# Attention groups in pairs: one projection of keys and values for two groups, queries per group

## Chip, cores and metric

One core of a Trainium2 chip (trn2) runs the whole program. The metric is the device time of one execution in microseconds; lower is better. TensorE does the matmuls and transposes into PSUM, VectorE (DVE), ScalarE (ACT) and GpSimd (POOL) do the element work, and SyncE (SP) issues nearly all DMAs. Each engine works through its own queue in order; semaphores order them against each other.

## The reference, cut

A gated transformer block over x of shape (4, 256, 256), four batches of 256 tokens with 256 features, and a context ctx of the same shape. First attention: the normed x is quantized to fp8 by four scales and projected to queries q and qx (16 heads of 128, in 8 groups of two), keys and values of x (8 groups of 128); the context is projected, unquantized, to keys and values (kx, vx) of the same 8 groups. Both query sets are normed over their 128 features, keys too; then

```python
scores = einsum('bsghd,btgd->bghst', q, k) / sqrt(128)
p = softmax(scores)
y = einsum('bghst,btgd->bsghd', p, v)      # once with k, v of x, once with kx, vx
# both y, quantized, times wproj, summed over all groups: the attention output
x1 = x + tanh(g_xattn) * attention(x, ctx)
x2 = x1 + tanh(g_ffn) * moe(norm(x1))      # 64 experts, 6 per token, 64 slots each, plus a shared one
```

## The kernel before

**Stages.** A prologue loads x and the context, norms x, quantizes it (quant_y on ScalarE, quant on VectorE, quant_sub on GpSimd) into xq, and turns the first weights. Then attention, fully unrolled. Then routing, and 32 pairs of experts in a loop. The change is in the prologue and in attention.

**Order of attention.** Group by group (g = 0 to 7), in each group batch by batch (b = 0 to 3): 32 steps. The pipeline has a lag of two: while step s is projected, step s-1 has its scores, softmax and transposed probabilities, and step s-2 its second product with v and its output projection. `body` on each engine writes this order out by hand, `steps` gives each step, `at(0)`, `at(1)`, `at(2)` are the steps at that lag.

**One step on TensorE** (L1487 on), with its names: `project(s, 0)` for the first 128 tokens, `fill_pT` r=3 of step s-2, TX (transposes of the normed qx and one query block, `fill_T`), scores 0 and 1, `fill_pv` of the cross half of s-2, scores 2, `project(s, 1)` for the other 128 tokens, `fill_pT` 0 and 1, scores 3, the output projection `fill_op` of s-2, `fill_pv` of the self half of s-1, TQ (transposes of q), `fill_pT` 2, TK (transposes of both keys).

**Projection.** `project` (L1356) has, per 128 tokens, 4 matmuls each for q (256 columns), k (128), v (128), qx (256), each as two feature chunks times two parts of the weights (the rounded weight, "hi", and its rest, "lo"), and 6 of 256 columns for the context's kx and vx. The moving operand is the weight, the stationary one xq or ctxT, all F32R. Result: both banks of proj_ps, q|k|v and qx|kx|vx. After it: `squares` (ScalarE, q and k blocks), `evac_v` (ScalarE), `sums` (VectorE), `rstd_of` (GpSimd, a power of -0.5 for 6 sums), `scaled` (VectorE, out of proj_ps into qk_tok, in 768 columns). Only then may the next `project` write proj_ps.

**After the turn.** ScalarE evacuates the transposes (`evac_Tq`, `evac_Tk`), rounds them (`qk_hi`), VectorE subtracts (`qk_lo`, L1031, SBUF from SBUF). Scores go through `maxes` (negmax, VectorE), `exps` (ScalarE), `recip` (VectorE), `p_norm` (GpSimd), `fill_pT`, `evac_pT` (VectorE), `fill_pv`. Then `y_of` (ScalarE, L758), `magic` (VectorE, three small operations, L1051 to L1057) and `round_cat` (GpSimd, an addition L532 and a subtraction L535 into catq) round y to fp8 values, for the self half (ty = 0) and the cross half (ty = 1). `fill_op` (L1442) needs catq of both halves. `add_acc` (VectorE, L1067) adds its result to acc; in VectorE's queue it stands ahead of `scaled` of the second 128 tokens, which TQ needs.

**Banks.** TX, TQ, TK, Vx, Vs, O and the weight transposes share two PSUM banks, aux_ps, in strict turns. Each fill waits until the fill two before it is drained (`pe_free`).

**Weights.** Per group, six DMAs bring q, k, v, qx, kx, vx rows into w_raw; four fills W0 to W3 centre or turn them (`fill_w`; q, k and kx rows are centred by a plain F32 matmul, which the trace shows as two instructions), `w_hi` (ScalarE) and `w_lo` (VectorE) drain them into wT, which is kept for two groups. wproj's fills are WP0 and WP1, drained by `wp_hi` and `wp_lo`. WEIGHTS_AT puts W0 in step 0, W1 in 1, WP0 and WP1 in 2, W2 and W3 in 3 of each group.

Of the kernel before, what the change touches and what calls it, by code (L numbers as in the profile page):

```python
# [5 lines left out]
def flamingo_kernel(nc: bass.Bass, t: dict, out: bass.AP):  # L6
# [26 lines left out]
    RING = 4  # L33
    XW = H + E + 2
# [9 lines left out]
    with ctx:  # L44
# [3 lines left out]
        def sem(name):  # L48
# [25 lines left out]
        sq = sb("sq", [P, 6 * D])  # L74
# [4 lines left out]
        smooth_g = sb("smooth_g", [P, 2, 4])  # L79
# [127 lines left out]
        smooth_ready = sem("smooth_ready")  # L207
# [6 lines left out]
        qk_hi_ready = {x: sem(f"qk_hi_ready_{x}") for x in ("TQ", "TK", "TX")}  # L214
        qk_lo_ready = {x: sem(f"qk_lo_ready_{x}") for x in ("TQ", "TK", "TX")}
# [62 lines left out]
        PRO = [f"w{i}" for i in range(4)]  # L278
        W_LOADS = 16 * 6

        WEIGHTS_AT = {"W0": 0, "W1": 1, "W2": 3, "W3": 3, "WP0": 2, "WP1": 2}

        LAG = {"TX": 1, "Vx": 2, "O": 2, "Vs": 1, "TQ": 0, "TK": 0}

        class Fill:

            def __init__(self, fills_before, drains_before, i):
                self.bank, self.filled, self.free = i % 2, fills_before + (i + 1), drains_before + i // 2  # L290
# [1408 lines left out]
```

## Time and profile before

| | us |
|---|---|
| median of 3 runs | 825.51 |
| lowest, highest | 823.78, 828.97 |
| the profiled execution | 825.61 |
| its span | 823.8 |

In the page, busy time of PE is modelled per instruction and overlaps, so rates are better taken from starts: where a line begins in the timeline and where the next begins. PEclk is the clock granted to TensorE as a share of 2.4 GHz. In the 40 slices of the span (20.6 us each) PE is busy 9 tenths and more from slice 5 to 30, which is attention's steady part; slices 1 to 3 are the prologue, 31 to 34 the end of attention with routing, and the rest the experts. DMA is busy at the two ends only.

### The profile page before, as it was taken

To read this page: it belongs to the slowest core of one execution; us is meant where nothing else is said; L and a number is where in the kernel's file an instruction comes from. 1 tells how busy PE (TensorE), PEld (TensorE's weight loads), DVE (VectorE), ACT (ScalarE), POOL (GpSimd) and SP (SyncE) were. 2 spreads that over 40 slices of the span, in tenths; PEclk is the share of its full clock that TensorE was granted. 3 is DMA by queue.
4 is the path that set the end of the run, shared out by engine and by line. 5 is a ranking of instruction groups with operands and counts; after the bars stand their busy time and mean duration, and the time that the engine had idled before them with its cause. 6 is when DMAs were issued, how large, how long until landed. Compare 5 with 4: busy or idle time off the path is not lost.

```text
span 823.8 us, 16353 instructions
## 1 busy us (share of the span) xinstructions
PE 760.4 (92%) x5307; PEld 630.2 (76%) x5307; DVE 621.7 (75%) x1330; ACT 475.7 (58%) x1266; POOL 459.4 (56%) x592
## 2 busy tenths in 40 slices
PE   3649999999999999999999999999987786999996
PEld 3548888888888888888888888887874554777775
DVE  7897888788888878888888888887887692444454
ACT  3646766777767677776767777666763231222221
POOL 3455766667676666667676666766665313222220
PEclk9758999999999999999999999999998796999999
DMA  6500010010001001000100100000000013666661
GB/s 198 154 26 1 27 52 2 27 53 2 1 27 52 1 28 52 2 1 28 52 1 27 53 2 11 16 2 0 2 1 0 21 46 106 190 186 189 190 198 52
DMA packets 44738, 42.81 MB, mean 52 GB/s; under 512 B 3973, under 2 KB 43642, under 8 KB 44666
## 3 DMA queue, kind: packets, MB, share of 16 engines
q1 hardware_dynamic: 43130, 36.62, 14.9%
q0 software_dynamic: 1536, 5.28, 2.3%
q8 instruction: 39, 0.64, 0.3%
q14 instruction: 33, 0.27, 0.1%
HBM read 39.52 MB, written 2.37 MB: 51 GB/s over the span
## 4 chain that ended last, share of the span: by engine, by line
PE 84%; DVE 8%; ACT 2%; SPq 2%; issue 1%; POOL 1%; DMA 1%; DVEq 0%; POOLq 0%; ACTq 0%
PE proj_ps L1372 14%; PE aux_ps L1427 13%; PE s_ps L1409 11%; PE out_ps L1633 8%; PE aux_ps L1442 8%; PE pT_ps L1418 6%; PE aux_ps L1391 6%; PE proj_ps L1379 5%; PE work_ps L1625 3%; PE aux_ps L1337 3%; PE work_ps L1647 2%; PE work_ps L1615 1%; DVE firsts L1241 1%; DVE rank L1243 1%; PE aux_ps L1455 1%
## 5 line engine op out<-in xcount | busy, mean ns | idle before, releaser
L745 ACT ACTIVATE p_sb<-s_ps,negmax 128x256 f32<-128x256 f32 x256 | 118.6, 473 | 54.2 <-DVE negmax L1035 53.4
L525 POOL TENSOR_SCALAR p_sb<-p_sb,rsum 128x256 f32<-128x256 f32 x256 | 121.1, 489 | 51.0 <-DVE rsum L1040 49.3
L1372 PE MATMUL proj_ps<-wT,xq 128*128 128x128 f32 (+1 forms) x1024 | 136.6, 287 | 4.8 <-issue 4.6
L1372 PEld LDWEIGHTS proj_ps<-wT,xq 128*128 128x128 f32 x1024 | 125.7, 195 | 7.6 <-issue 5.4
L1046 DVE COPY pT_sb<-pT_ps 128x512 f32<-128x512 f32 x128 | 87.6, 685 | 55.2 <-PE pT_ps L1418 54.4
L1427 PE MATMUL aux_ps<-pT_sb,v_sb 128*128 128x512 f32 x256 | 122.4, 600 | 2.7 <-DVE pT_sb L1046 2.7
L1409 PE MATMUL s_ps<-kT,qT 128*128 128x256 f32 x768 | 117.3, 296 | 7.1 <-DVE kT L1031 6.8
L532 POOL TENSOR_TENSOR y_bf<-y_bf,mg_bf 128x512 bf16<-128x512 bf16 x64 | 86.2, 1347 | 65.1 <-DVE mg_bf L1057 65.1
L1409 PEld LDWEIGHTS s_ps<-kT,qT 128*128 128x128 f32 x768 | 99.2, 193 | 10.8 <-DVE kT L1031 7.2
L702 ACT ACTIVATE sq<-proj_ps 128x768 f32<-128x768 f32 x64 | 52.0, 812 | 82.0 <-PE proj_ps L1379 82.0
L517 POOL TENSOR_TENSOR rstd<-var,minus_half 128x6 f32<-128x6 f32 x64 | 85.8, 1340 | 5.5 <-POOL var L513 0.4
L535 POOL TENSOR_TENSOR catq<-y_bf,mg_bf 128x512 fp32r<-128x512 bf16 x64 | 84.8, 1325 | 5.0
L1035 DVE TENSOR_REDUCE negmax<-s_ps 128x2 f32<-128x512 f32 x128 | 85.2, 680 | 2.0 <-PE s_ps L1409 1.8
L758 ACT ACTIVATE y_bf<-aux_ps,smooth_g 128x256 bf16<-128x256 f32 x128 | 54.0, 478 | 37.8 <-issue 37.3
L1633 PE MATMUL out_ps<-eo,onehot 128*128 128x256 f32 x512 | 73.3, 295 | 0.6 <-ACT eo L869 0.6
L1442 PE MATMUL aux_ps<-wpT,catq 128*128 128x256 f32 x512 | 68.9, 289 | 4.7 <-POOL catq L535 4.7
L1633 PEld LDWEIGHTS out_ps<-eo,onehot 128*128 128x128 f32 x512 | 65.4, 191 | 9.9 <-issue 8.6
L1418 PE MATMUL pT_ps<-ident,p_sb 128*128 128x128 f32 x512 | 71.8, 273 | 0.5 <-POOL p_sb L525 0.5
L1391 PEld LDWEIGHTS aux_ps<-ident,qk_tok 128*128 128x128 f32 x384 | 42.5, 142 | 37.9 <-DVE qk_tok L1021 32.0
L1427 PEld LDWEIGHTS aux_ps<-pT_sb,v_sb 128*128 128x128 f32 x256 | 44.7, 193 | 34.9 <-issue 34.9
L623 POOL DMA_INDIRECT gx<-rows_dram,idx_cur x32 | 32.5, 1017 | 66.0 <-DVE w_slot L1257 56.1
L1442 PEld LDWEIGHTS aux_ps<-wpT,catq 128*128 128x128 f32 x512 | 65.0, 195 | 5.5 <-issue 5.0
(163 smaller groups left out, 1386.5 us busy)
## 6 DMA issues: line engine op xcount, KB each, us to landing
w_up<-in_L_ffn_gate_up_proj SPq DMA_DIRECT2D x32, 384.0 KB, 3.5
w_down<-in_L_ffn_down_proj SPq DMA_DIRECT2D x32, 192.0 KB, 3.4
wp_raw<-in_L_xattn_wproj SPq DMA_DIRECT2D x16, 256.0 KB, 2.9
w_raw<-in_L_xattn_wq SPq DMA_DIRECT2D x8, 256.0 KB, 2.6
w_raw<-in_L_xattn_wqx SPq DMA_DIRECT2D x8, 256.0 KB, 3.6
w_raw<-in_L_xattn_w_kv_x SPq DMA_DIRECT2D x16, 128.0 KB, 3.5
rows_dram<-xs SPq DMA_DIRECT2D x1, 1288.0 KB
x_sb<-in_x SPq DMA_DIRECT2D x4, 256.0 KB, 3.4
```

What stands on the lines that cost most here:

```text
L517: nc.gpsimd.tensor_tensor(rstd[:, tt, :], var6[:, tt, :], minus_half[:, 0:6], ALU.pow).then_inc(rstd_ready, 1)
L525: ins = nc.gpsimd.tensor_scalar(p_sb[:, r, st, :], p_sb[:, r, st, :], rsum[:, r, st:st + 1], 1.0, ALU.mult, ALU.mult)
L532: nc.gpsimd.tensor_tensor(yc_bf[:, ty, :], yc_bf[:, ty, :], mg_bf[:, ty, :], ALU.add).then_inc(catq_ready, 1)
L745: ins = nc.scalar.activation(p_sb[:, r, st, :], s_ps[:, r % 2, st, :], ACT.Exp, bias=negmax[:, r, st:st + 1], accum_out=psum_row[:, r, st: ...
L1046: nc.vector.tensor_copy(pT_sb[:, r // 2, r % 2, :, :], pT_ps[:, r % 2, :, :]).then_inc(pT_ready, 1)
L1372: nc.tensor.matmul(dst, xq[:, s.b, ty, c, tt * P:(tt + 1) * P], wT[:, s.gpar, part, c, bank * 512 + at:bank * 512 + at + width], start=(c ...
L1391: ins = nc.tensor.transpose(aux_ps[:, f.bank, a * SEQ + tt * P:a * SEQ + (tt + 1) * P], qk_tok[:, tt, blk * D:(blk + 1) * D], ident[:, :])
L1409: ins = nc.tensor.matmul(s_ps[:, k % 2, st, :], qT[:, a, ty, h, st * P:(st + 1) * P], kT[:, b, ty, :], start=(i == 0), stop=(i == 2))
L1418: ins = nc.tensor.transpose(pT_ps[:, r % 2, tt, st * P:(st + 1) * P], p_sb[:, r, st, tt * P:(tt + 1) * P], ident[:, :])
L1427: ins = nc.tensor.matmul(aux_ps[:, f.bank, :], v_sb[:, s.b, tt, ty, :], pT_sb[:, ty, :, tt, :], start=(tt == 0), stop=(tt == TPB - 1))
L1442: ins = nc.tensor.matmul(aux_ps[:, f.bank, tt * H:(tt + 1) * H], catq[:, s.par, blk, tt * P:(tt + 1) * P], wpT[:, part, blk, :], start=(bl ...
L1633: ins = nc.tensor.matmul(out_ps[:, n, :], onehot[:, u % 2, n * P:(n + 1) * P], eo[:, part, :], start=False, stop=False, skip_group_check=True)
```

## The change

Attention runs batch by batch over pairs of groups: for pair j (groups 2j and 2j+1) and batch b, the keys and values of both groups are projected together and then each group has a sub-step of its own. There are 32 sub-steps `Sub(a)`: n = a // 2 counts pair and batch (NU = 16), gi = a % 2 is the group in the pair.

- `project_kv(n, t)` does 128 tokens: k and v of x for both groups, 4 matmuls of 256 columns each, and kx, vx of both groups in 6 of 512. It stands at the head of an iteration: even iterations i have (n = i/2, t = 1), odd ones ((i+1)/2, 0). The very first, (0, 0), stands ahead of the loop.
- `project_q(s)` does q and qx of one group for both 128-token tiles, 16 matmuls of 256 columns, where `project(s, 1)` stood. `squares_q`, `sums`, `rstd_q` (8 sums) and `scaled_q` follow in one go with 1,024 columns; those of kv have 512 and 4 sums.
- TK is split into TKs (at the place after `fill_pT` 1 and the weight slot 3, before scores 3) and TKx (the end), in even iterations only, each for both groups. `evac_Tk` and `k_hi` for TKs stand ahead of exps 2 on ScalarE, `qk_lo` ahead of `add_acc` on VectorE; for TKx they stand at the head of the next iteration, as TK did.
- Weights: wkvT (one copy for the pair) and wqT (two, by group); fills KV (four per pair, two blocks of four centred) and WQ (two per group, all centred). `weight_fills` puts WQ of group 2j+1 in iteration 0 of eight, WP of 2j in 1, WP of 2j+1 in 3 (slots 1 and 2: behind TX, behind Vx), all four KV of the next pair in 6 (slots 1, 2, 2, 3) and WQ of 2j+2 in 7 (slots 2, 3).
- wpT has two copies. The copies smooth_g go: `y_of` reads rvec. v_sb becomes a ring of 5. k_tok and q_tok take the place of qk_tok.
- Prologue: wq of group 0 is loaded into the expert buffer, ahead of the scalars; gate and shared weights go through w_raw and are loaded late; expert pairs 2 and 3 are loaded once all queries are normed. Ahead of the loop stand `project_kv(0, 0)`, two WQ fills, `quant(1)`. In iteration 0, `quant(2)` stands between sums and `scaled_kv` of (0, 1), and `quant(3)` between sums and `scaled_q` of sub-step 0; on GpSimd `quant_sub(2)` is ahead of `rstd_q`, `quant_sub(3)` behind it.

The core of the diff (semaphore arithmetic, names, the loads and the pieces just told in words are left out):

```diff
-        wT = sb("wT", [P, 2, 2, HC, 8 * P], F32R)
-        wpT = sb("wpT", [P, 2, NTYPE * HPG, H], F32R)
+        wkvT = sb("wkvT", [P, 2, HC, NTYPE, 4 * P], F32R)
+        wqT = sb("wqT", [P, 2, 2, HC, 4 * P], F32R)
+        wpT = sb("wpT", [P, 2, 2, NTYPE * HPG, H], F32R)
...
+        def weight_fills(i, slot):
+            j, at = i // 8, i % 8
+            nxt = j + 1 < G // 2
+            if at == 6 and nxt:
+                return [("KV", c, x, j + 1) for c, x in {1: KV_ORDER[0:1], 2: KV_ORDER[1:3], 3: KV_ORDER[3:4]}[slot]]
+            if at == 7 and nxt:
+                return {2: [("WQ", 0, 2 * j + 2)], 3: [("WQ", 1, 2 * j + 2)]}.get(slot, [])
+            if j < G // 2 and at in (0, 1, 3) and slot < 3:
+                return [{0: ("WQ", slot - 1, 2 * j + 1), 1: ("WP", slot - 1, 2 * j), 3: ("WP", slot - 1, 2 * j + 1)}[at]]
+            return []
...
-                for ty, bank, at, width in ((0, 0, 0, 256), (1, 0, 256, 128), (2, 0, 384, 128), (3, 1, 0, 256)):
-                    dst = proj_ps[:, bank, at:at + width]
+            def project_kv(n, t):
+                j, b = n // NB, n % NB
+                seq = kv_seq(n, t)
...
+                wait(pe, qk_normed, seq)
+                wait(pe, v_ready, 2 * n + t)
+                for ty in range(2):
                     for c in range(HC):
                         for part in range(2):
-                            nc.tensor.matmul(dst, xq[:, s.b, ty, c, tt * P:(tt + 1) * P],
-                                             wT[:, s.gpar, part, c, bank * 512 + at:bank * 512 + at + width],
+                            nc.tensor.matmul(proj_ps[:, 0, ty * 256:(ty + 1) * 256],
+                                             xq[:, b, 1 + ty, c, t * P:(t + 1) * P],
+                                             wkvT[:, part, c, 0, ty * 256:(ty + 1) * 256],
                                              start=(c == 0 and part == 0), stop=(c == HC - 1 and part == 1))
...
-                    ins = nc.tensor.matmul(proj_ps[:, 1, 256:512], ctxT[:, a, c, tok], wT[:, s.gpar, w, c, 768:1024],
+                    ins = nc.tensor.matmul(proj_ps[:, 1, :], ctxT[:, a, c, tok], wkvT[:, w, c, 1, :],
                                            start=(i == 0), stop=(i == len(terms) - 1))
...
+            def project_q(s):
+                seq = q_seq(s.a)
...
+                wait(pe, qk_normed, seq)
+                wait(pe, v_ready, min(s.a + 2, 2 * NU))
+                for t in range(TPB):
+                    for x in range(2):
+                        for c in range(HC):
+                            for part in range(2):
+                                ins = nc.tensor.matmul(proj_ps[:, t, x * 256:(x + 1) * 256],
+                                                       xq[:, s.b, 3 * x, c, t * P:(t + 1) * P],
+                                                       wqT[:, s.gi, part, c, x * 256:(x + 1) * 256],
+                                                       start=(c == 0 and part == 0), stop=(c == HC - 1 and part == 1))
...
+            for i in range(NSUB + MAXLAG):
+                s0, s1, s2, kv = sub(i), sub(i - 1), sub(i - 2), kv_at(i)
+                if kv:
+                    project_kv(*kv)
+                if s2:
+                    fill_pT(s2, 3)
+                if s1:
+                    fill_Tq(s1, 1)
+                fill_weights(i, 1)
+                if s1:
+                    scores(s1, 0)
+                    scores(s1, 1)
+                if s2:
+                    fill_pv(s2, 1)
+                fill_weights(i, 2)
+                if s1:
+                    scores(s1, 2)
+                if s0:
+                    project_q(s0)
+                if s1:
+                    fill_pT(s1, 0)
+                    fill_pT(s1, 1)
+                fill_weights(i, 3)
+                if s0 and s0.gi == 0:
+                    fill_Tk(s0.n, 0)
+                if s1:
+                    scores(s1, 3)
...
+                if s2:
+                    fill_op(s2)
+                if s1:
+                    fill_pv(s1, 0)
+                if s0:
+                    fill_Tq(s0, 0)
+                if s1:
+                    fill_pT(s1, 2)
+                if s0 and s0.gi == 0:
+                    fill_Tk(s0.n, 1)
```

## Rows read from the trace of the kernel before

**Rows 1.** The page, part 1: busy us, share and instructions of each engine.

```profile
PE 760.4 (92%) x5307; PEld 630.2 (76%) x5307; DVE 621.7 (75%) x1330; ACT 475.7 (58%) x1266; POOL 459.4 (56%) x592
```

**Rows 2.** Windows: us, busy PE, PEld, DVE, ACT, POOL (instructions); clock, DMA share, GB/s.

```profile
28.00:66.00 38.00, 21.67 (x114) 20.22 (x114) 33.01 (x42) 23.19 (x57) 18.58 (x10) 0.68 0.16 45
...
100.00:200.00 100.00, 100.00 (x722) 85.69 (x721) 83.37 (x170) 70.27 (x193) 67.92 (x91) 1.00 0.09 28
```

**Rows 3.** Groups by line and form, TensorE: narrow projection matmuls, count, busy us, mean ns.

```profile
L1372 PE MATMUL proj_ps<-wT,xq 128*128 128x128 f32 x512 | 66.0, 273 | 0.0
```

**Rows 4.** Timeline of TensorE, two steps of groups 3 and 4: start, length, line.

```profile
290.51 2.09 PE L1372 MATMUL proj_ps<-wT,xq 128*128 128x256 f32 x16
...
360.61 0.66 PE L1391 MATMUL aux_ps<-ident,qk_tok 128*128 128x128 f32 x4
...
362.06 2.09 PE L1372 MATMUL proj_ps<-wT,xq 128*128 128x256 f32 x16
...
365.15 0.60 PE L1391 MATMUL aux_ps<-ident,qk_tok 128*128 128x128 f32 x4
...
370.40 2.11 PE L1372 MATMUL proj_ps<-wT,xq 128*128 128x256 f32 x16
372.35 0.89 PE L1379 MATMUL proj_ps<-wT,ctxT 128*128 128x256 f32 x6
373.07 1.04 PE L1418 MATMUL pT_ps<-ident,p_sb 128*128 128x128 f32 x8
373.86 0.96 PE L1409 MATMUL s_ps<-kT,qT 128*128 128x256 f32 x6
374.66 2.06 PE L1442 MATMUL aux_ps<-wpT,catq 128*128 128x256 f32 x16
376.55 1.88 PE L1427 MATMUL aux_ps<-pT_sb,v_sb 128*128 128x512 f32 x4
378.42 0.66 PE L1391 MATMUL aux_ps<-ident,qk_tok 128*128 128x128 f32 x4
```

**Rows 5.** Timeline of ScalarE in the same step.

```profile
368.54 0.22 ACT L745 ACTIVATION_READ_ACCUMULATOR p_sb<-s_ps,negmax 128x1 f32 x1
368.86 0.47 ACT L745 ACTIVATE p_sb<-s_ps,negmax 128x256 f32<-128x256 f32 x1
...
369.77 0.84 ACT L758 ACTIVATE y_bf<-aux_ps,smooth_g 128x256 bf16<-128x256 f32 x2
```

**Rows 6.** Timeline of GpSimd and VectorE in the same step.

```profile
363.37 1.54 POOL L532 TENSOR_TENSOR y_bf<-y_bf,mg_bf 128x512 bf16<-128x512 bf16 x1 [1.61 <-DVE mg_bf L1057]
...
373.17 1.16 POOL L535 TENSOR_TENSOR catq<-y_bf,mg_bf 128x512 fp32r<-128x512 bf16 x1
...
375.74 1.33 POOL L517 TENSOR_TENSOR rstd<-var,minus_half 128x6 f32<-128x6 f32 x1
...
370.64 0.30 DVE L1051 TENSOR_SCALAR y_bf<-y_bf 128x512 bf16<-128x512 bf16 x1 [0.22 <-ACT y_bf L758]
...
376.75 0.69 DVE L1067 TENSOR_TENSOR acc<-aux_ps,acc 128x512 f32<-128x512 f32 x1 [0.30 <-PE aux_ps L1442]
...
377.43 0.94 DVE L1021 TENSOR_TENSOR qk_tok<-proj_ps,rstd 128x768 f32<-128x768 f32 x1
```

**Rows 7.** Groups by line and form, ScalarE: copies of 256 and 512 columns, mean ns.

```profile
L707 ACT ACTIVATE v_sb<-proj_ps 128x256 f32<-128x256 f32 x64 | 24.7, 385 | 0.0
...
L696 ACT ACTIVATE wpT<-aux_ps 128x512 fp32r<-128x512 f32 x16 | 9.6, 603 | 0.0
```

**Rows 8.** Timeline of the prologue, all engines.

```profile
17.39 0.62 DVE L944 TENSOR_SCALAR wscale<-vec,scal 128x2 f32<-128x2 f32 x4 [1.57 <-DMA scal<-in_g_ffn]
...
56.43 4.43 POOL L501 TENSOR_TENSOR xq<-v_sb,y_bf 128x2048 fp32r<-128x2048 bf16 x1 [3.34 <-DVE v_sb L956]
...
56.87 4.54 DVE L1031 TENSOR_TENSOR kT<-qk_f,kT 128x512 fp32r<-128x512 f32 x1
...
61.46 2.93 PE L1409 MATMUL s_ps<-kT,qT 128*128 128x256 f32 x12 [4.45 <-DVE kT L1031]
```

More of the change, by code:

```diff
@@ L362, in wait, with __init__ @@
+        FILL_AT = {name: i for i, name in enumerate(all_fills())}
+        class Fill:
+            def __init__(self, *name):
+                i = FILL_AT[name]
+                self.bank, self.filled, self.free, self.drained = i % 2, i + 1, i // 2, i // 2 + 1
         def wait(eng, s, value):
@@ L463, in _ @@
+            sp.wait_ge(qk_normed, 2 * NSUB)
+            for u in range(2, RING):
+                load_pair(u, u)
             sp.wait_ge(f_const_ready, 1)
@@ L1015, in scaled, with weights_lo, sums @@
-            def scaled(s, tt):
-                dve.wait_ge(rstd_ready, s.n * 2 + (tt + 1))
-                dve.wait_ge(v_ready, s.n * 2 + (tt + 1))
-                if s.before():
-                    dve.wait_ge(aux_filled, s.before().fill("TX").filled)
+            def weights_lo(i, slot):
+                for kind, a, *at in weight_fills(i, slot):
+                    {"KV": kv_lo, "WQ": wq_lo, "WP": wp_lo}[kind](a, *at)
+            def sums(seq, w):
+                dve.wait_ge(sq_ready, seq + 1)
+                nc.vector.tensor_reduce(ss[:, w - 4:2 * w - 4], sq[:, 0:w * D].rearrange("p (a d) -> p a d", d=D), AX.X,
+                                        ALU.add).then_inc(ss_ready, 1)
@@ L1393, in fill_T, with fill_Tk @@
+            def fill_Tk(n, ty):
+                f = Fill("TKx" if ty else "TKs", n)
+                pe.wait_ge(qk_normed, kv_seq(n, 1) + 1)
+                pe_free(f)
+                for gi in range(2):
+                    for t in range(TPB):
+                        at = (2 * ty + gi) * D
+                        ins = nc.tensor.transpose(aux_ps[:, f.bank, gi * SEQ + t * P:gi * SEQ + (t + 1) * P],
+                                                  k_tok[:, t, at:at + D], ident[:, :])
                 ins.then_inc(aux_filled, 1)
@@ L1401, in scores @@
                 ty, h = k // 2, k % 2
-                for name in ("TK", "TX" if ty else "TQ"):
-                    pe.wait_ge(qk_lo_ready[name], s.n + 1)
-                if s.first and k < 2:
+                pe.wait_ge(qk_lo_ready["TKx" if ty else "TKs"], s.n + 1)
+                pe.wait_ge(qk_lo_ready["TX" if ty else "TQ"], s.a + 1)
+                if s.a == 0 and k < 2:
                     pe.wait_ge(yT_ready, 3 + k)
```

983 lines of the change are left out of this document (488 added, 495 removed).

## Prediction

> **What bounds the kernel now.** I read the page first: TensorE is busy 92% of the span, VectorE 75% [rows 1]. The windows say where: from 100 to 200 us it is busy all the time at full clock, VectorE 83%, ScalarE 70%, GpSimd 68% [rows 2]. So attention's steady steps are paced by TensorE, and each other engine has room only on average.
>
> Prices come from the timeline of one step [rows 4]. The 16 projection matmuls from 370.40 to 372.35 take 1.95 us, 0.122 each; the six of L1379 take 0.72, 0.120 each; the 16 of L1442 1.89, 0.118 each. L1379 and L1442 are 256 columns wide [rows 4], L1372 has 512 of its 1,024 matmuls at 128 columns [rows 3]. With its eight wide ones at 0.118 to 0.12, its eight narrow ones still cost 0.12 or more: a matmul costs the same at 128 and at 256 columns. The step comes round every (362.06 - 290.51) / 4 = 17.89 us [rows 4]. Weight transposes take part of it: a group has 28 instructions of 128 columns for w (a centred block is two) and 8 for wp; at the 0.1 us of the eight from 373.07 to 373.86 [rows 4] that is 3.5 us per group, 0.88 per step. So 17.01 us is the bare step, 34.0 two of them.
>
> TensorE is full, but just. The output projection starts at 374.66 and catq was finished at 373.17 + 1.16 = 374.33: 0.33 to spare. After it comes add_acc at 376.75, then `scaled` from 377.43 to 378.37, and the TQ transposes start at 378.42, the moment it has ended [rows 4, 5, 6]. That chain (output projection, add_acc, scaled, TQ) has nothing to spare.
>
> **Removed.** Per pair of groups and batch, 88 projection matmuls become 60: k and v go from 32 of 128 columns to 16 of 256, the context product from 24 of 256 to 12 of 512, and q stays at 32 of 256. For 512 columns the trace has no F32R row. Below, two 256s less one fixed cost (0.22); above, the F32 rows of L1427, four in 1.87 us, 0.47 each [rows 4]. I take 0.24, twice the 256, which it is nearest in kind. Then a pair costs 48 x 0.12 + 12 x 0.24 = 8.64 us where it cost 88 x 0.12 = 10.56. 1.92 us x 16 pairs = 30.7 us less work for TensorE.
>
> The Trainium skill, "TensorE: Matmul & The Clock Gate", section "Back-to-back issue gap", has an isolated gap of columns / 2.4 + 2.5 ns: about 56 ns for 128 columns and 109 for 256. By it the merge streams the same 18,432 columns per pair and saves next to nothing. The 0.12 us of the narrow matmuls here speaks against that.
>
> **Beside it, at nothing.** ScalarE: evac_v comes half as often at 512 columns (a copy of 512 takes 0.60, of 256 0.385 [rows 7], so 64 x 0.385 - 32 x 0.60 = 5.4 us less), and the four k evacuations of a pair become two; it is an engine with gaps. Squares, sums and `scaled` keep their elements and count. The 16 copies of smooth_g go. The loads keep their bytes and have an iteration or more of time. TensorE's work covers all this; without cover it would be a gain, not a loss.
>
> **What is moved, and what is late next.** project_q now does both token tiles, so scaled_q has 1,024 columns: from 0.69 at 512 and 0.94 at 768 [rows 6] it takes 1.21, 0.27 more, all on the chain without slack. Its rstd took 1.33 for 6 columns at 375.74 [rows 6] and takes at most 8/6 of it, 1.77, for 8. Before, it was ready at 377.07, 6.67 after project; project is 0.74 shorter, squares and sums 0.22 + 0.27 longer, rstd 0.44: 6.86 after project_q starts at the latest. add_acc frees VectorE at about 7.0 (below: 4.3 + 1.89 + 0.2 + 0.68). So it hides by 0.1 us or more; uncovered, each 0.1 costs 3 us over the kernel.
>
> The catq chain is the one I expect to pace the step. Walk it from TQ:
> - TQ to the issue of the TX transposes is 365.15 - 360.61 = 4.54 us [rows 4]. project_kv is 2.40 instead of 2.66, and small waits ahead of TK go: 4.15, and 3.75 in the iteration that has no TKx.
> - TX to y_of is 369.77 - 365.15 = 4.62 [rows 4, 5]. In it lay wp_hi (0.60 for 512 columns [rows 7], some of it under its neighbour); evac_v is 0.21 longer; exps at 368.86 waited 0.2 for negmax [rows 5], which comes earlier now. 4.1.
> - y_of to magic 0.87, magic to the end of catq 374.33 - 370.64 = 3.69, to TensorE 0.05 [rows 5, 6].
> - output projection to TQ is 378.42 - 374.66 = 3.76 [rows 4], plus the 0.27: 4.03.
>
> Sum 16.9 and 16.5; the unrounded terms give 33.3 for a pair. TensorE's own work is 34.0 - 1.92 = 32.1, with the few small waits of before still in it. It would start the output projection 3.5 to 3.9 us after project_q and gets catq after 4.3, so it waits 0.4 to 0.8 there. **34.0 against 33.3: of 1.92 us per pair only 0.7 arrive.**
>
> **Weight transposes.** Their work is the same, 7.0 us per eight iterations. Those behind Vx (iterations 0, 1, 3, 6 and 7) lie ahead of TensorE's new gap and eat it, 0.35 to 0.4 in four of them and the 0.78 of an odd iteration in the last, less a part in 6: about 1.9 us are absorbed. A fill ahead of exps takes ScalarE about 0.2 longer than TensorE (0.53 against 0.35 for wp), twice: 0.4. In iteration 6 all four KV fills come together. The banks alternate, so the second behind Vx needs the bank that y_of drains, and y_of stands behind the first fill's kv_hi and both exps: about 1.25 us late. The output projection needs the bank of the fourth, which kv_lo drains behind sums and evac_pT: about 1.1 late. That takes the place of the 0.4 for catq, so some 2.05 reach TQ. Eight iterations: 4 x 33.3 + 7.0 - 1.9 + 0.4 + 2.05 = 140.75 against 8 x 17.89 = 143.1. 2.35 less per eight, over iterations 2 to 31 8.8 us; the last eight have no KV fill and no stall, 2 more: **10.8 us less.** If nothing waited it would be 30 x 0.96 = 29, if catq comes 0.4 us later per step, none.
>
> **Prologue.** Everything ahead of the first projection flows from wscale at 17.39, which waits for the scalars' DMA [rows 8]. 3 MB of x, context and weights land ahead of them by then, so the 0.5 MB of wq that now go first are 2 us or more; fewer pieces in kv_hi and kv_lo give 0.9 back. Then the order costs: q's projection waits for scaled_kv(0,1), which stands behind quant(2); scaled_q behind quant(3) (3.3 us); and rstd_q behind quant_sub(2). TensorE is mostly idle here and its granted clock is 0.68 on average from 28 to 66 us [rows 2], near its lower level of 1.2 GHz for much of it, so I price project_kv at 4.5 us and project_q at 3.9 there. Walking the four queues so, I get the TQ transposes at 62 and the first scores at about 69.7, with one wp fill ahead; they start at 61.46 now [rows 8]. Some of the 8.2 is weight work done early. **7.4 us more.** Bounds: 3 (the lock below no longer hits k's subtraction) and 11 (it hits once more).
>
> A lock is seen here: kT's subtraction of 512 columns, started at 56.87, took 4.54 us where an addition of that size takes 0.69 [rows 6], and ended with GpSimd's quant_sub, which ran from 56.43 for 4.43 [rows 8]. The Trainium skill, "SBUF — State Buffer", says the pair of ports shared by VectorE and GpSimd is an exclusive lock for the whole instruction. The trace agrees by that row. In the new order k's subtraction starts just before quant_sub(3).
>
> **Tail and experts.** Unchanged work; loads of pairs 2 and 3 come once all queries are normed, long before use. 0, give or take 1.
>
> **Sum.** The profiled execution took 825.61 us (span 823.8 and 1.8 around it), the median of the runs is 825.51, so no correction. 825.6 - 10.8 + 7.4 = 822.2, say 822.
>
> **Rivals.**
> - TensorE stays the bound (0.25). For it: it is 100% busy in steady state and the others average 83% at most [rows 2]. Against: the two chains above. The step falls by 0.96 less 0.1, 26 us over 30 iterations, the prologue takes 3: about 802.
> - The catq chain gets longer (0.19). GpSimd's add there takes 1.16 us at 373.17 but its sister for the self half 1.54 at 363.37 [rows 6], with VectorE subtracting from SBUF meanwhile. If the new order puts such work (TKs) under the cross half too, both adds lose 0.35, 0.7 per step: 30 x 0.7 = 21, 843. It decides from 0.4 us per step on, where the time passes 833.8.
> - Narrow matmuls cost half and nothing is saved (0.03): then TensorE has no relief, the step stays 17.89 plus the 0.27 of scaled_q, 8 us over 30, and the prologue takes 7: about 841. The page of TensorE named above gives this one. The 512-column matmul at 0.47 instead of 0.24 would add 1.4 us per step, over 40 us, and belongs here too.
> - Forecast, 812 to 831: 0.53.
>
> **Numbers.** About 1% (8.3 us) is what a measurement can tell from no change. The forecast's own range is 812 to 831; about 0.15 of its 0.53 lies under 817.3. Faster: 0.25 + 0.15 = 0.40. Slower: most of the slow rivals, 0.19. Same: 0.41. The range 799 to 838 leaves the outer part of the fast rival (0.08) and of the slow ones (0.12) out.
>
> **What would show it.** Projection matmuls 0.12 each and 0.24 at 512: the price. In a steady step, the output projection waiting 0.4 to 0.8 us for catq, and TQ about 0.4 for scaled_q: the pacing. In iteration 6, waits of a KV fill and of the output projection for drained banks. First scores near 70 us. TensorE's busy share under 100% between 100 and 600. It would be wrong if TensorE shows no gaps there (then near 802), if the adds of GpSimd are all near 1.5 us, or if the first scores come by 64 us.

## The result and the profile after

| | before | after |
|---|---|---|
| median of 20 runs, us | 826.04 | 822.19 |
| lowest | 823.78 | 819.44 |
| the profiled execution | 825.61 | 820.62 |
| its span | 823.8 | 818.8 |

The ratio is 0.9952, with a 95% interval from 0.9942 to 0.9962: 0.5% faster, within the 1% that the prediction called no change. 822 was forecast. One of the 20 executions of the changed kernel took 3932 us; it counts in the median, but not in the ratio.

The page of the changed kernel, part 1, answers to [rows 1]; the chain of waits that ended last, part 4, stands beside it.

```profile
PE 724.2 (88%) x4859; PEld 586.4 (72%) x4859; DVE 607.0 (74%) x1290; ACT 464.3 (57%) x1178; POOL 455.8 (56%) x592
...
PE 50%; DVE 19%; ACT 12%; issue 9%; POOL 7%; SPq 2%; DMA 1%; DVEq 0%; ACTq 0%; POOLq 0%
```

TensorE has 448 matmuls less and 36 us less busy time, and the span is 5 us shorter. It holds half of the last chain, where it held 84% before. The windows, in the columns of [rows 2]:

```profile
28.00:66.00 38.00, 21.51 (x120) 18.82 (x119) 24.69 (x43) 24.11 (x55) 19.76 (x10) 0.78 0.28 87
100.00:200.00 100.00, 95.24 (x654) 79.98 (x654) 82.06 (x161) 69.81 (x177) 66.80 (x91) 1.00 0.09 27
```

In steady state TensorE was busy all the time; now it is idle for 5% of it. The prologue's clock is higher on average than it was, 0.78 for 0.68. The view of waits (engine, line, what it waited for: us in total, times, longest) names two places:

```profile
PE aux_ps L1471 <- DVE q_tok L1083: 15.3, 32, 6.6
PE aux_ps L1534 <- POOL catq L551: 15.0, 23, 2.8
```

The same two before, 6.3 and 4.7 us in two waits each:

```profile
PE aux_ps L1391 <- DVE qk_tok L1021: 6.3, 2, 6.1
PE aux_ps L1442 <- POOL catq L535: 4.7, 2, 2.8
```

The timeline of TensorE, iteration 12 and the next output projection, answers to [rows 4]:

```profile
255.49 1.19 PE L1433 MATMUL proj_ps<-wkvT,xq 128*128 128x256 f32 x8
256.52 1.57 PE L1442 MATMUL proj_ps<-wkvT,ctxT 128*128 128x512 f32 x6
...
262.66 2.08 PE L1457 MATMUL proj_ps<-wqT,xq 128*128 128x256 f32 x16
267.10 2.14 PE L1534 MATMUL aux_ps<-wpT,catq 128*128 128x256 f32 x16 [0.34 <-POOL catq L551]
269.09 1.88 PE L1520 MATMUL aux_ps<-pT_sb,v_sb 128*128 128x512 f32 x4
271.23 0.66 PE L1471 MATMUL aux_ps<-ident,q_tok 128*128 128x128 f32 x4 [0.26 <-DVE q_tok L1083]
...
284.33 2.14 PE L1534 MATMUL aux_ps<-wpT,catq 128*128 128x256 f32 x16 [0.75 <-POOL catq L551]
```

and GpSimd, which writes catq there until 266.96:

```profile
265.80 1.16 POOL L551 TENSOR_TENSOR catq<-y_bf,mg_bf 128x512 fp32r<-128x512 bf16 x1
```

L1433 and L1442 are project_kv, L1457 project_q, L1534 is the output projection, L1520 the second product with v, L1471 with q_tok the TQ transposes. From the scores ahead of it, at 265.81, to the output projection it is 1.29 us where it was 0.80 [rows 4], so 0.5 are lost (0.9 in the next iteration, where the wait shown is 0.75). From there to TQ it is 4.13 where it was 3.76: nearly 0.4 lost.

Where the 5 us of span between the two profiled executions come from (the medians are 3.9 apart) is read at one landmark, the output projections. For the kernel before (L1442) in iterations 2, 10, 18, 26 and 31:

```profile
88.45 1.82 PE L1442 MATMUL aux_ps<-wpT,catq 128*128 128x256 f32 x14
231.56 1.70 PE L1442 MATMUL aux_ps<-wpT,catq 128*128 128x256 f32 x13
...
517.73 2.06 PE L1442 MATMUL aux_ps<-wpT,catq 128*128 128x256 f32 x16
...
606.36 2.12 PE L1442 MATMUL aux_ps<-wpT,catq 128*128 128x256 f32 x16
```

and for the kernel after:

```profile
90.78 2.15 PE L1534 MATMUL aux_ps<-wpT,catq 128*128 128x256 f32 x16 [0.34 <-POOL catq L551]
232.92 2.15 PE L1534 MATMUL aux_ps<-wpT,catq 128*128 128x256 f32 x16 [0.35 <-POOL catq L551]
...
517.19 2.15 PE L1534 MATMUL aux_ps<-wpT,catq 128*128 128x256 f32 x16 [0.35 <-POOL catq L551]
...
601.82 2.14 PE L1534 MATMUL aux_ps<-wpT,catq 128*128 128x256 f32 x16 [0.75 <-POOL catq L551]
```

Up to iteration 2 the new kernel loses 2.33. From there to iteration 31 it takes 511.04 against 517.91, 6.87 less: 0.96 in each of three periods of eight iterations (142.14 against 143.11) and 4.0 in the last five, which have no key/value fills. What follows is 0.46 shorter: 2.33 - 6.87 - 0.46 = -5.0. In the other profiled executions, in either order, that last stretch lasts 215.4 to 217.9 us, once 220.6, so 0.46 there says nothing.

### The profile page after: what moved, and what is told of

The parts are those of the page before. It is cut to its first block, busy times and chain, and to the rows that moved or that the text cites. A ratio compares the mean times of both kernels' runs of the same rounds, so it can differ in the third digit from the quotient of the medians.

```text
span 818.8 us, 15329 instructions
## 1 busy us (share of the span) xinstructions
PE 724.2 (88%) x4859; PEld 586.4 (72%) x4859; DVE 607.0 (74%) x1290; ACT 464.3 (57%) x1178; POOL 455.8 (56%) x592
## 4 chain that ended last, share of the span: by engine, by line
PE 50%; DVE 19%; ACT 12%; issue 9%; POOL 7%; SPq 2%; DMA 1%; DVEq 0%; ACTq 0%; POOLq 0%
PE out_ps L1717 8%; PE aux_ps L1534 8%; PE proj_ps L1442 5%; ACT p_sb L792 5%; DVE q_tok L1083 4%; PE aux_ps L1471 4%; PE pT_ps L1510 4%; PE proj_ps L1433 4%; PE work_ps L1709 3%; POOL y_bf L548 3%; POOL catq L551 3%; PE work_ps L1731 2%; PE s_ps L1501 2%; ACT y_bf L806 2%; PE proj_ps L1457 2%
## 5 line engine op out<-in xcount | busy, mean ns | idle before, releaser
L541 POOL TENSOR_SCALAR p_sb<-p_sb,psum_row 128x256 f32<-128x256 f32 x256 | 121.1, 488 | 78.9 <-DVE psum_row L1102 78.8
L1520 PE MATMUL aux_ps<-pT_sb,v_sb 128*128 128x512 f32 x256 | 121.2, 595 | 3.5 <-DVE pT_sb L1108 3.5
L1501 PE MATMUL s_ps<-kT,qT 128*128 128x256 f32 x768 | 115.1, 292 | 6.0 <-DVE qT L1093 3.8
L526 POOL TENSOR_TENSOR rstd<-var,minus_half 128x8 f32<-128x8 f32 (+1 forms) x64 | 86.6, 1352 | 5.5 <-POOL var L522 0.4
L1534 PE MATMUL aux_ps<-wpT,catq 128*128 128x256 f32 x512 | 70.9, 293 | 17.7 <-POOL catq L551 15.0
L806 ACT ACTIVATE y_bf<-aux_ps,rvec 128x256 bf16<-128x256 f32 x128 | 53.9, 478 | 51.0 <-PE aux_ps L1520 51.0
L551 POOL TENSOR_TENSOR catq<-y_bf,mg_bf 128x512 fp32r<-128x512 bf16 x64 | 79.7, 1245 | 5.0
L1534 PEld LDWEIGHTS aux_ps<-wpT,catq 128*128 128x128 f32 x512 | 65.4, 197 | 22.3 <-issue 16.9
L1457 PE MATMUL proj_ps<-wqT,xq 128*128 128x256 f32 x512 | 67.8, 286 | 5.5 <-DVE k_tok L1072 5.5
L1520 PEld LDWEIGHTS aux_ps<-pT_sb,v_sb 128*128 128x128 f32 x256 | 44.4, 191 | 35.2 <-issue 35.2
L1457 PEld LDWEIGHTS proj_ps<-wqT,xq 128*128 128x128 f32 x512 | 64.3, 193 | 5.7 <-DVE wqT L1025 5.7
L1063 DVE TENSOR_REDUCE ss<-sq 128x8 f32<-128x1024 f32 (+1 forms) x64 | 60.5, 945 | 9.3 <-ACT sq L727 5.0
L1510 PEld LDWEIGHTS pT_ps<-ident,p_sb 128*128 128x128 f32 x512 | 59.4, 140 | 5.9 <-POOL p_sb L541 1.8
```

The source lines that it names most:

```text
L526: nc.gpsimd.tensor_tensor(rstd[:, at], var8[:, at], minus_half[:, 0:w], ALU.pow).then_inc(rstd_ready, 1)
L541: ins = nc.gpsimd.tensor_scalar(p_sb[:, r, st, :], p_sb[:, r, st, :], rsum[:, r, st:st + 1], 1.0, ALU.mult, ALU.mult)
L551: nc.gpsimd.tensor_tensor(catq[:, s.gi, ty * HPG:(ty + 1) * HPG, :].rearrange("p a b -> p (a b)"), yc_bf[:, ty, :], mg_bf[:, ty, :], ALU.s ...
L1457: ins = nc.tensor.matmul(proj_ps[:, t, x * 256:(x + 1) * 256], xq[:, s.b, 3 * x, c, t * P:(t + 1) * P], wqT[:, s.gi, part, c, x * 256:(x + ...
L1501: ins = nc.tensor.matmul(s_ps[:, k % 2, st, :], qT[:, a, ty, h, st * P:(st + 1) * P], kT[:, b, ty, s.gi, :], start=(i == 0), stop=(i == 2))
L1510: ins = nc.tensor.transpose(pT_ps[:, r % 2, tt, st * P:(st + 1) * P], p_sb[:, r, st, tt * P:(tt + 1) * P], ident[:, :])
```

## The experiments

The theory: the 29 us taken from TensorE are real, and TensorE hands nearly all of them back as waits for catq and scaled_q, in the fills of iteration 6 and in the prologue. The table has all twelve runs. "Eight" is the period of eight iterations from iteration 2 to 10, us; the last two columns are TensorE's waits for catq and for scaled_q (before: `scaled`) in us, by the view of waits.

| run | median us | ratio to before (95%) | eight | catq | q |
|---|---|---|---|---|---|
| before | 825.9 to 826.6 | | 143.11 | 4.7 | 6.3 |
| after | 822.19 | 0.9952 (0.9942 to 0.9962) | 142.14 | 15.0 | 15.3 |
| a1_round_on_dve | 816.25 | 0.9885 (0.9862 to 0.9907) | 141.65 | 2.1 | 23.9 |
| a2_round_on_dve_before | 823.87 | 0.9977 (0.9963 to 0.9992) | 142.81 | 2.7 | 6.3 |
| b1_split_v | 834.22 | 1.0102 (1.0080 to 1.0124) | 145.36 | 14.4 | 15.2 |
| b2_split_q | 827.36 | 1.0011 (0.9997 to 1.0026) | 143.38 | 5.7 | 15.3 |
| c_kv_fills_early | 823.63 | 0.9973 (0.9956 to 0.9991) | 142.64 | 13.7 | 15.2 |
| d_prologue_order | 822.65 | 0.9955 (0.9939 to 0.9970) | 142.18 | 14.7 | 14.0 |
| f_all_three | 818.71 | 0.9902 (0.9878 to 0.9926) | 142.27 | 2.1 | 23.0 |
| h_before_less_lo | 820.52 | 0.9927 (0.9902 to 0.9952) | 141.17 | 7.6 | 7.3 |
| g_no_round_add | 809.62 | 0.9807 (0.9784 to 0.9831) | 139.67 | 1.6 | 20.0 |
| ha_before_less_lo_round | 811.10 | 0.9823 (0.9801 to 0.9844) | 139.78 | 2.9 | 8.4 |
| k_keep_busy | 817.16 | 0.9897 (0.9877 to 0.9917) | 142.14 | 14.3 | 10.2 |
| a1k_best | 813.97 | 0.9853 (0.9831 to 0.9876) | 141.67 | 2.4 | 18.7 |

**An addition of GpSimd's moved.** In the changed kernel (round_cat and magic; the waits' counts follow):

```diff
-   nc.gpsimd.tensor_tensor(yc_bf[:, ty, :], yc_bf[:, ty, :], mg_bf[:, ty, :], ALU.add)
+   if ty == 0:
+       nc.gpsimd.tensor_tensor(yc_bf[:, ty, :], yc_bf[:, ty, :], mg_bf[:, ty, :], ALU.add)
    ...
+   if ty == 1:                                    # at the end of magic
+       nc.vector.tensor_tensor(yc_bf[:, ty, :], yc_bf[:, ty, :], mg_bf[:, ty, :], ALU.add)
```

> The changed kernel, with the first of the two additions of round_cat for type 1 (1.16 us on GpSimd) made by VectorE at the end of magic, at about 0.4 us. Theory (the relief of TensorE is turned into waits for catq): catq is ready some 0.75 us sooner in each iteration, the output projection's waits for catq (15.0 us in 23) nearly go, and the rest of the step follows until scaled_q sets the pace: 8 to 14 us less than the changed kernel's 822, about 811. Rival (scaled_q, whose 0.26 us wait stands in front of the transposes TQ in each iteration, holds the step by itself; the wait for catq only moves): within 2 us of 822. Rival (VectorE is what is short): slower by up to 32 x 0.4.

816.25, 6 us less than the changed kernel: short of the 8 to 14, beyond the rivals' 2. The timeline of this run, the iteration that answers to the one above:

```profile
265.29 1.16 POOL L552 TENSOR_TENSOR catq<-y_bf,mg_bf 128x512 fp32r<-128x512 bf16 x1 [1.02 <-DVE y_bf L1125]
266.32 1.21 DVE L1064 TENSOR_REDUCE ss<-sq 128x8 f32<-128x1024 f32 x1
266.86 2.07 PE L1539 MATMUL aux_ps<-wpT,catq 128*128 128x256 f32 x16
268.02 1.65 POOL L526 TENSOR_TENSOR rstd<-var,minus_half 128x8 f32<-128x8 f32 x1
269.24 0.69 DVE L1136 TENSOR_TENSOR acc<-aux_ps,acc 128x512 f32<-128x512 f32 x1
269.92 1.21 DVE L1084 TENSOR_TENSOR q_tok<-proj_ps,rstd 128x1024 f32<-128x1024 f32 x1
271.18 0.66 PE L1476 MATMUL aux_ps<-ident,q_tok 128*128 128x128 f32 x4 [0.52 <-DVE q_tok L1084]
```

catq is there at 266.45 and the output projection no longer waits for it (in every second iteration some 0.13 us are left). TQ waits longer instead, 0.52 for 0.26: add_acc ends at 269.93, rstd at 269.67, and scaled_q takes 1.21 after both. Over the kernel the waits for catq fall by 12.9 us and those for scaled_q rise by 8.6. (The two profiled executions are only 3.2 us apart; this one fell at the top of its five runs.)

> The same edit in the kernel before, whose catq has some 0.3 us of slack ahead of the output projection. Theory: within 2 us of 826. Rival (round_cat on GpSimd held the kernel before as well, so that the gain belongs to the edit and not to what the change left behind): 8 to 14 us less.

In the kernel before the same edit brings 2.4 us, not much outside the theory's 2, and nothing like the rival's 8 to 14. catq was hardly a bound there: from iteration 2 to 31 it is 1.0 us.

**The addition left out.** To part GpSimd's chain from VectorE's 0.42 us: as above, without the two lines for VectorE.

> The changed kernel with the addition of round_cat for type 1 left out altogether (nothing in its place, so catq of the image-context half is wrong by the rounding and the output is not the reference's). It takes 1.16 us out of the catq chain and puts nothing on VectorE. Theory (once catq is early, the step is held by add_acc and scaled_q, which run one after the other between the output projection and TQ, not by GpSimd): the 15 us of waits for catq go, the waits of TQ for scaled_q rise to some 22, and the time is that of the run with the addition on VectorE, 816, or up to 3 us less for the 0.42 us that VectorE does not spend. Rival (the catq chain is still first): 808 or less, as 0.4 us more per iteration than in that run would arrive.

809.62: 12.6 less than the changed kernel, 6.6 less than with the addition on VectorE. My bound of 3 us for VectorE's share was too low; the time lies between the theory's 813 and the rival's 808. The eight shows where: 139.67 against 141.65, 2.0 for eight additions of 0.42. Four iterations gain 0.34 to 0.45 each, one 0.2, and the three whose weight fills hold the step at most 0.11. In iterations 12 and 13 together, 33.46 us with the addition on VectorE and 32.67 without it, 0.67 of the 0.79 lie between the output projection and TQ, 0.14 ahead of the output projection. With the addition on VectorE the sums started at 266.32, the squares being ready at 266.08, and add_acc ended after rstd. So once catq is early, it is mostly VectorE's own queue up to scaled_q that holds the step, and only a rest of it the catq chain.

**The same relief in the old order.** In project of the kernel before, the low part of the k and v weights is dropped:

```diff
+   parts = 1 if width == 128 else 2
    for c in range(HC):
-       for part in range(2):
+       for part in range(parts):
```

> The kernel before with the low parts of the key and value weights of the self side left out of project: 8 of its matmuls in each of the 32 steps, about 29 us of TensorE at 0.11 to 0.12 each, as much as the change takes away, with the old order of everything else (the output is then not the reference's: those products are missing). Theory (the chain through magic and round_cat paces any order once TensorE is relieved): the waits for catq rise here as well and 10 to 18 us of 29 arrive, 808 to 816. Rival (the relief is lost only to what the change adds: its wider statistics, its fills, its prologue): 26 to 30 us arrive, 796 to 800.

820.52: 6 of 29 us arrive, fewer than even the theory had. The same step in both kernels, TensorE's timeline. Before:

```profile
393.01 2.05 PE L1442 MATMUL aux_ps<-wpT,catq 128*128 128x256 f32 x16
...
401.32 0.60 PE L1391 MATMUL aux_ps<-ident,qk_tok 128*128 128x128 f32 x4
401.68 1.70 PE L1409 MATMUL s_ps<-kT,qT 128*128 128x256 f32 x12
...
409.93 0.96 PE L1409 MATMUL s_ps<-kT,qT 128*128 128x256 f32 x6
410.76 0.48 PE L1442 MATMUL aux_ps<-wpT,catq 128*128 128x256 f32 x2
```

With eight matmuls fewer:

```profile
388.80 2.05 PE L1443 MATMUL aux_ps<-wpT,catq 128*128 128x256 f32 x16
...
396.65 0.60 PE L1392 MATMUL aux_ps<-ident,qk_tok 128*128 128x128 f32 x4
397.46 1.69 PE L1410 MATMUL s_ps<-kT,qT 128*128 128x256 f32 x12 [0.21 <-DVE kT L1031]
...
405.25 0.96 PE L1410 MATMUL s_ps<-kT,qT 128*128 128x256 f32 x6
406.53 1.66 PE L1443 MATMUL aux_ps<-wpT,catq 128*128 128x256 f32 x12 [0.32 <-POOL catq L535]
```

17.75 us against 17.73 from one output projection to the next. The gap ahead of the scores grew from 0.36 to 0.81 and the one ahead of the output projection from 0.83 to 1.28: 0.90 together, all of the 0.91 that the eight matmuls took. In its other steps a part arrives, 0.2 to 0.4 each; from iteration 2 to 31 it is 6.4 us. So the loss is no price of the pairing alone; the old order meets it too.

> The kernel before with the same 8 matmuls per step left out as in the run with the low parts missing (the output lacks those products), and with the addition of round_cat for type 1 on VectorE. Theory (in the old order too the chain to catq is what meets a relieved TensorE, with the low part of kT behind it): the 7.6 us of waits for catq go, and 4 to 8 us less than that run's 820.5, about 814. Rival (the waits for kT's low part, 11.8 us, hold the old order by themselves): within 2 us of 820.5.

811.10, 9.4 less than the run before it, more than the 4 to 8 expected, and the rival is out: 12.9 us of waits for kT's low part are still there. But not all of it is attention. From iteration 2 to 31 the four profiled executions take 517.91 (before), 511.55 (relief), 516.94 (edit) and 505.22 (both): the relief alone is worth 6.4, the edit alone 1.0, both 12.7. So the edit is worth 6.3 on the relieved kernel, within the 4 to 8. The rest of the 9.4 lies mostly behind attention, where the run with the relief alone spent 3.1 us more than the kernel before, some of it at a lower granted clock in routing (0.66 from 644 to 654 us, where the kernel before has 0.83 in the matching stretch). The two are limits in series.

**Four matmuls more, in two places.** The value half of project_kv, and one block of project_q, in two halves of 128 columns:

```diff
-   for ty in range(2):                             # project_kv: 256 columns each
+   for ty, at, width in ((0, 0, 256), (1, 256, 128), (1, 384, 128)):
```

```diff
-   for x in range(2):                              # project_q: 256 columns each
+   for x, at, width in ((0, 0, 256), (1, 256, 256)) if t else ((0, 0, 128), (0, 128, 128), (1, 256, 256)):
```

> The changed kernel with the value half of project_kv in two 128-column halves: 4 more matmuls per call, ahead of TX and of the chain that leads to catq. Theory: each costs 0.12 us as at 256 columns, and nothing hides them there: +0.48 in each of 32 calls, +15 us, to 837. Price rival (a 128-column matmul costs half of one of 256): no more than +2. Rival (TensorE has slack all over the step): +2 to +5.

834.22, 12.0 more. From the start of L1433 to that of L1442 it is 1.41 us (260.97 to 262.38) where it was 1.03: 0.38 for four more matmuls, and 32 x 0.38 = 12.2. With the four left at 256 columns at 0.129, the eight narrow ones cost 0.11 each. The price rival is out, and ahead of TX each 0.1 us is paid in full.

> The changed kernel with one query block of project_q in two 128-column halves: the same 4 matmuls per iteration, but in the stretch between Q and the output projection, where TensorE waits for catq. Theory: they fill the wait of 0.34 to 0.75 us, and only delay squares_q, so +2 to +6 us. Rival (wherever TensorE's work stands it is on the path): +15 us, as in the run with the value half split.

827.36, 5.2 more, as expected. The waits for catq fell from 15.0 to 5.7 and took the work up. From one output projection to the next, iterations 4 and 5 last 33.82 together (before the split 33.81), but iterations 6, 7 and 8, in which fills stand in the gap, lose 0.41 each: 1.24 per eight, 3.7 over the three that have such fills. The last five iterations lose nothing. The rest lies ahead of iteration 2, where the two profiled executions are 4.0 apart, in part by the clock: project_kv(0, 1) took 3.91 us for 2.42.

**The fills of iteration 6.**

```diff
-   {1: KV_ORDER[0:1], 2: KV_ORDER[1:3], 3: KV_ORDER[3:4]}[slot]
+   {1: KV_ORDER[0:2], 2: KV_ORDER[2:3], 3: KV_ORDER[3:4]}[slot]
```

> The changed kernel with two of iteration 6's key/value weight fills in slot 1 and one in slot 2 (it has one and two). Theory: the 0.94 us in which the third fill waits for y_of to empty the bank of Vx goes in each of the three such iterations, and perhaps part of the 0.88 us that the output projection waits there for kv_lo: 2 to 5 us less than the changed kernel's 822. Rival (iteration 6 is held by VectorE's and ScalarE's emptying of four banks, wherever the fills stand): within 1 us.

823.63, 1.4 more, against the theory and with the rival at best. Its timeline in iteration 6:

```profile
294.10 0.68 PE L1380 MATMUL aux_ps<-center,w_raw 128*128 128x128 f32 x4 [0.30 <-ACT qk_f L755]
297.28 1.99 PE L1520 MATMUL aux_ps<-pT_sb,v_sb 128*128 128x512 f32 x4 [0.85 <-DVE wkvT L1011]
306.10 2.18 PE L1534 MATMUL aux_ps<-wpT,catq 128*128 128x256 f32 x16 [0.88 <-DVE wkvT L1014]
```

The wait of 0.94 for y_of is gone; 0.30 for TX's bank and 0.85 for kv_lo, now in front of Vx, took its place. Two banks in turn are emptied no faster by filling them sooner.

**The prologue's order.** The scalars' loads go right behind load_kv(0, 0), and in iteration 0

```diff
-   quant(3)                                        # behind sums of q
    scaled_q(s0)
+   quant(3)
```

> The changed kernel with the scalars' DMAs issued right behind load_kv(0, 0), and with quant(3) behind scaled_q of iteration 0 on VectorE. Theory (the prologue's 4.6 us later first scores are an order of DMAs and of VectorE's queue): wscale comes back at 17.4, and scaled_q of iteration 0 starts when rstd is there, 1 us sooner: first scores 2.5 to 3.5 us sooner, near 63, and 2 to 3.5 us less than 822. Rival (the prologue waits for the chain project_kv, project_kv, project_q, which is longer by one link than the old one and runs at half clock): at most 1 us.

wscale came at 17.43 and the first scores at 64.13 instead of 66.02, 1.9 sooner where 2.5 to 3.5 were expected. But at the context product of iteration 2 (L1442 in this kernel) it is 0.8 behind (80.98 against 80.20), and the median is that of the changed kernel: the rival's number, though not for the rival's reason. Three rows of its timeline tell what took the gain:

```profile
60.75 4.48 POOL L509 TENSOR_TENSOR xq<-v_sb,y_bf 128x2048 fp32r<-128x2048 bf16 x1 [4.66 <-DVE v_sb L990]
61.44 4.35 DVE L1093 TENSOR_TENSOR kT<-qk_f,kT 128x512 fp32r<-128x512 f32 x1 [0.16 <-ACT kT L786]
...
69.69 3.49 PE L1457 MATMUL proj_ps<-wqT,xq 128*128 128x256 f32 x16
```

kT's subtraction, 0.69 otherwise, ran into quant_sub, which occupied GpSimd from 60.75 to 65.23. The scores of the other half then waited 2.63 us (1.47 in the changed kernel), and TensorE, having stood idle, did project_q in 3.49 us where the changed kernel's took 2.13: its granted clock averages 0.83 from 70 to 80 us, where the changed kernel has 1.00, the level of 2.4 GHz. That the port pair of VectorE and GpSimd is held by one of them for a whole instruction is what the Trainium skill says, "SBUF — State Buffer", section "SBUF: two separate sides"; the row agrees, 4.35 for 0.69.

> The edits of three runs together in the changed kernel: the addition on VectorE, the fills one slot earlier, the prologue's order. If they remove waits of separate places, the gains add: 6 + 3 + 2.5, about 811. If the addition on VectorE takes what the others give (VectorE is the next to be short): 814 to 816.

818.71, above both. The expectation was written before the single runs had shown that two of the three edits bring nothing. What they measured, 5.9 less, 1.4 more and 0.5 more, does add up, to 818.2: the fills cost 0.6 per eight (0.5 alone), and the prologue's gain was lost again. It is 2.5 slower than the moved addition by itself.

**TensorE kept busy.** The clock seen there led to the last edit; keep_busy(n) transposes ident n times into pT_ps, whose content nobody reads any more:

```diff
+   if i == 0: keep_busy(40)
    project_q(s0)
    ...
    fill_Tk(s0.n, 0)
+   if i == 0: keep_busy(50)
```

> The changed kernel with 40 transposes of the identity into an unused bank ahead of project_q of iteration 0 and 50 more behind TKs of iteration 0, in the two stretches in which TensorE waits (5.5 and 6.6 us). Theory (the prologue pays for its waits twice: TensorE, idle, is granted half the clock afterwards): the granted clock of 50 to 60 us rises from 0.50 to near 1, project_q of iteration 0 takes 1.9 us where it took 3.6, the first scores come 2 us sooner, and the time is 2 to 3 us less than 822. Rival (the waiting is of VectorE and GpSimd, whose clock does not change, and the transposes only get in the way): within 1 us, or up to 2 slower.

817.16, 5.0 us less in the medians, at the price of 90 useless instructions; 2 to 3 were expected. The window from 50 to 60 us, first of the changed kernel with a granted clock of 0.50 (1.2 GHz), then of this one with 1.00 (2.4 GHz), and the rows that answer to its prologue:

```profile
50.00:60.00 10.00, 3.43 (x17) 3.03 (x16) 6.17 (x7) 2.32 (x3) 5.59 (x4) 0.50 0.34 105
...
50.00:60.00 10.00, 8.48 (x77) 8.24 (x76) 6.17 (x7) 2.92 (x4) 7.25 (x4) 1.00 0.35 107
```

```profile
49.11 2.13 PE L1457 MATMUL proj_ps<-wqT,xq 128*128 128x256 f32 x16 [0.16 <-issue]
58.65 0.66 PE L1471 MATMUL aux_ps<-ident,q_tok 128*128 128x128 f32 x4 [1.52 <-DVE q_tok L1083]
62.73 1.68 PE L1501 MATMUL s_ps<-kT,qT 128*128 128x256 f32 x12
```

The changed kernel's rows are

```profile
48.39 3.75 PE L1457 MATMUL proj_ps<-wqT,xq 128*128 128x256 f32 x16 [5.50 <-DVE k_tok L1072]
59.56 1.12 PE L1471 MATMUL aux_ps<-ident,q_tok 128*128 128x128 f32 x4 [6.57 <-DVE q_tok L1083]
66.02 1.67 PE L1501 MATMUL s_ps<-kT,qT 128*128 128x256 f32 x12
```

The first scores come 3.3 us sooner, iteration 2 as well, and the eight is unchanged at 142.14. The two profiled executions are 3.5 apart; what makes it 5.0 in the medians no trace shows. The Trainium skill, "Perfetto Trace Analysis", section "Matmul Optimizations", wants matmuls issued back to back in batches because the engine's power follows its use; the windows agree, 0.50 against 1.00. How much the kernel before would gain by the same was not tried.

> The run with the addition on VectorE and the one with the added transposes together. If keeping TensorE busy gives its 2 to 3 us and the places are separate: 813 to 814. If the transposes bring nothing: 816.

813.97, as expected: 1.5% under the kernel before, and about 1% under the changed one. The transposes are worth 2.3 us here in the medians, where they were worth 5.0 alone; at iteration 2 the profiled executions have them at 4.0 here and 3.3 alone.

## Why the prediction was right, and where its steps were not

**Price.** Right. Starts in the timeline of after: 16 of project_q in 1.92 us (0.120), 8 in 1.03 (0.129), 6 of 512 columns in 1.41 (0.235; 0.24 was taken). A pair costs 2 x 2.44 + 2 x 1.92 = 8.72 against 10.56, so 29.4 us less in all for the 30.7 forecast. In the split run a matmul of 128 columns took 0.11. The isolated gap in the Trainium skill, "TensorE: Matmul & The Clock Gate", section "Back-to-back issue gap", would be half of that; the page says itself that it under-counts a stream of narrow matmuls, and gives about 81 ns per matmul there. The measurement decides.

**Pacing by catq.** Right in kind: the output projection waits 0.34 and 0.75 for catq (0.4 to 0.8 forecast) and TQ 0.26 for scaled_q (0.4), and the moved addition removes the first. By the terms: TQ to TX 3.72 and 4.14 (3.75, 4.15); TX to y_of 4.11 and 4.33 (4.1); magic to catq 3.60 (3.69); output projection to TQ 4.13 (4.03). The pair is 33.81, not 33.3. The terms mis-sized are the last, 0.1 twice, and TX to y_of behind TKx, where kT's subtraction took 1.34 us beside GpSimd's round_cat and pushed exps and y_of back by 0.2; the others are off by less than 0.1 and nearly cancel.

```profile
273.99 1.53 POOL L548 TENSOR_TENSOR y_bf<-y_bf,mg_bf 128x512 bf16<-128x512 bf16 x1 [1.62 <-DVE mg_bf L1120]
...
274.73 1.34 DVE L1093 TENSOR_TENSOR kT<-qk_f,kT 128x512 fp32r<-128x512 f32 x1 [0.22 <-ACT kT L786]
```

This is the lock of [rows 8] in small. Started while such an addition or quant_sub ran on GpSimd, the subtraction ended 0.55 us after that instruction's end each time: here (275.52 and 276.07), in [rows 8] (60.86 and 61.41) and in the run with the prologue's order (65.23 and 65.78). Beside rstd's instruction of 4 to 8 columns it keeps its 0.7. The second rival named that pairing, with TKs as its place and GpSimd's additions as what it slows; it was TKx, and VectorE's subtraction.

**Eight iterations.** 142.14 against 140.75: 1.4 too little, of which the four pairs are 2.0, in part offset by the fills. So 2.9 us arrive over three eights where 7 were forecast, which makes this the second step that was mis-sized; the iterations behind them gave 4.0 for 3.8. The stalls of iteration 6 were named rightly, each somewhat too long: 0.94 for 1.25, 0.88 for 1.1. Steady part and end of attention together: -6.9 and -0.5 against -10.8.

**Prologue.** +7.4 was forecast and +2.33 measured at iteration 2 (2.2 to 2.9 over the profiled executions with the same prologue), so this is the step that failed most. wscale came 1.5 late (2 forecast), TQ at 59.56 (62), the first scores at 66.02 (69.7). TQ is thus 2.4 us of the 3.7 by which the walk was long, and the project_kv behind it, 4.04 for 4.5, another 0.5. And k's low part started at 57.69, just ahead of quant_sub(3) at 57.85, and took 0.68 us instead of the 4.54 of [rows 8]:

```profile
57.69 0.68 DVE L1093 TENSOR_TENSOR kT<-qk_f,kT 128x512 fp32r<-128x512 f32 x1
57.85 4.45 POOL L509 TENSOR_TENSOR xq<-v_sb,y_bf 128x2048 fp32r<-128x2048 bf16 x1 [0.57 <-DVE v_sb L990]
```

That is the condition under which the prediction put its lower bound of 3, and the time came out near it; the run with the prologue's order shows the other case. Two things more were priced wrong, both by the clock. project_kv(0, 1) took 2.42 us for the 4.5 priced; no other profiled execution shows that, and the run with the addition on VectorE took 4.41 for it and reached TQ 1.3 later. And of the 8.2 us by which the first scores were to be late, 0.8 were to be made up by iteration 2; of the 4.6 that they were late, 2.2 were made up, 1.2 of it in the first scores themselves, which take 1.51 us from start to start where they took 2.73.

The two errors have opposite signs, 3.5 too much gain and 5 too much loss. The number 822 is right by that luck as much as by the mechanism; a kernel without such a prologue would have been forecast 3.5 us too fast.

**Rivals.** "TensorE stays the bound", 802, is out: it has gaps in every iteration, and even the old order kept only 6 of 29 us. The slower ones did not come: GpSimd's addition for the cross half still takes 1.16 us and the one for the self half 1.53, and the narrow matmuls cost nearly what the wide ones do.

## What to carry to other kernels

An engine at 100% with another chain 0.3 us behind it gives back no more than about that, whatever is taken off it: here 0.12 of 0.92 us per iteration with the change, 0.21 of 0.91 in the old order. Walk that second chain before pricing a relief, and treat the two edits as one, since in attention 6.4 and 1.0 us apart made 12.7 together. Measure a wait from start to start against the old pitch: the waits shown on a matmul row were 0.1 to 0.25 us shorter than the time lost. In a prologue, look at the granted clock where TensorE idles, as work after the gap pays for it too.

## What the runs showed that I had not expected

- Ninety empty transposes in a prologue brought iteration 2 forward by 3.3 us in one kernel and 4.0 in another (5.0 and 2.3 in the medians), by the clock: project_q 3.55 us from start to start without them, 1.96 with them.
- The clock of the prologue differs between executions of like kernels: project_kv(0, 1) took 1.18 and 1.56 us for its two parts in the profile of after, 2.04 and 2.23 in that of the split q. Differences of 1 to 2 us ahead of 60 us say nothing there.
- 0.42 us on VectorE cost 0.25 us per iteration on average, and up to 0.45 where no fills hold the step, although VectorE's busy share is 76%: its queue is full between magic and scaled_q.
- kT's low part (128x512, both operands in SBUF), started while GpSimd is in round_cat's addition or in quant_sub, ends 0.55 us after GpSimd's instruction does, be that 1.5 or 4.4 us long.
